# Routed feed-forward layers: slot tiles taken in the order in which they fill, beside the row scatter

## Chip, cores and metric

The kernel runs on one core of one Trainium2 chip. The metric is the device time of one execution in microseconds (us); a lower time is better. The program alternates graph layers and feed-forward layers over 3125 nodes with 256 features each.

## What is computed

Four graph layers and four feed-forward layers (numbered 0 to 3) follow each other. Layers 0, 2 and 3 are mixtures of eight experts in which every token uses its two best experts; these three are "routed". Cut to what matters for one of them:

```python
logits = xn @ Wr + br
top_vals, top_idx = top_k(logits, 2)
w = softmax(top_vals)                 # layer 3: top-2 of a softmax over 8, renormalised
for e in range(8):
    h = act(xn @ W1[e] + b1[e])       # 256 -> 512 (layer 3: 256 -> 256); gelu, relu, gelu
    y += w[:, e] * (h @ W2[e] + b2[e])
```

In layers 2 and 3 the result is added to the tokens. Layer 3's sum also has the tokens' own normalised rows in it.

## The kernel before

**Tiling.** The 3125 tokens lie in 25 token tiles of 128 rows (`TILES`). A token takes two slots, one at each of its two experts. Each expert's slots start at a multiple of 128, so there are at most 56 slot tiles (`SLOT_TILES`), and each slot tile belongs to one expert. A slot holds a record of 258 floats: the normalised row, its gate and the number of the output row.

**Stages of a routed layer**, in program order; every engine runs its part of each stage in order:

- `Project` normalises the rows and computes the logits, and leaves the rows in `dispatch.records` (in `big_a`). In layer 3, `AddOwnNormalised` (VectorE lines 1588 to 1593, ScalarE line 1599) comes next.
- `Route` (VectorE, lines 1883 to 1961) picks two experts per token, computes the gates (ScalarE's exp is line 1867) and, in `place`, every token's two slots (`d.slots`, line 1839), then the expert and the valid rows of each slot tile (1842 to 1846) and the gate table (1953 to 1961).
- `ScatterRows` (GpSimd, line 2349) writes the records to the DRAM tensor `rows_by_slot` with 25 indirect DMAs for the first choice and 25 for the second, one per token tile. Gate and token number are replaced in place between the two (lines 2362 and 2363), and each half is waited for. It is a background stage; `RoutedExperts` joins it.
- `BiasStart` (lines 1991 to 2036) adds the gated second bias to the tokens.
- `RoutedExperts` goes through the 56 slot tiles in the order of their numbers. SP loads the expert's W1 (line 2424, ring of 3 buffers) and the tile's rows (line 2429, ring of 6) after it has waited for `up(j-3)`. TensorE does, in step j, `turn(j+2)` (transposes, line 2450), `up(j+1)` (line 2462) and `down(j)` (line 2473). ScalarE copies b1 (2500) and applies the activation (2508). VectorE copies the turned rows (2520 or 2524), sets output numbers (2535) and multiplies the result by the gate (2541). GpSimd scatters it to `outputs_by_token` (line 2548, ring of 4).
- `Combine` reads both outputs of each token back and adds them.

**What sets the order.** A stage that is not in the background starts on an engine when the other engines have finished all earlier foreground stages and those that it joins (`Core.run`, lines 210 to 216): each engine drains and then raises its stage counter. Since the slot tiles are taken by number, slot tile 0 needs rows from every token tile, and all 50 scatters have landed before SP asks for the first row.

Of the kernel before, what the change touches and what calls it, by code (L numbers as in the profile page):

```python
# [21 lines left out]
P = 128  # L22
# [92 lines left out]
class Core:  # L115


    def __init__(self, nc, ctx, T, out):
# [43 lines left out]
        self.by_slot = nc.dram_tensor("rows_by_slot", [(SLOT_TILES + 1) * P, RECORD], F32, kind="Internal").ap()  # L162
# [1583 lines left out]
class Route(Stage):  # L1746


    def __init__(self, c, logits, kind, dispatch=None):
# [15 lines left out]
        if dispatch is not None:  # L1765
            self.picked, self.total, self.so_far, self.one = (part(T * EXPERTS) for _ in range(4))
            self.count, self.chunks, self.ends, self.start, self.end, self.shift = (part(EXPERTS) for _ in range(6))
            self.chunks_i = part(EXPERTS).bitcast(I32)
            self.slot = part(2 * T)
            self.real, self.trash = part(1), part(1)  # L1770
            self.slot_number, self.begun, self.over = (part(SLOT_TILES) for _ in range(3))
            self.slot_number_i = part(SLOT_TILES).bitcast(I32)
            self.compared = part(SLOT_TILES * EXPERTS).rearrange("p (j e) -> p j e", e=EXPERTS)
# [19 lines left out]
    def gpsimd(self, pool):  # L1793
        c, d = self.c, self.dispatch
        pool.memset(c.earlier[:, :], 1.0).then_inc(self.constants.sem, 1)
        pool.iota(self.slot_number_i, [[P, SLOT_TILES]], base=0, channel_multiplier=1).then_inc(self.constants.sem, 1)
        pool.iota(d.ids, [[P, SLOT_TILES]], base=2 * TILES * P, channel_multiplier=1).then_inc(self.constants.sem, 1)
        pool.iota(d.records_i[:, :, D + 1], [[P, TILES]], base=0, channel_multiplier=1
                  ).then_inc(self.constants.sem, 1)
        pool.iota(d.second_id, [[P, TILES]], base=TILES * P, channel_multiplier=1).then_inc(self.constants.sem, 1)  # L1800
# [4 lines left out]
    def place(self, dve, step):  # L1805
# [4 lines left out]
        step(dve.tensor_copy(self.slot_number, self.slot_number_i))  # L1810
        step(dve.tensor_scalar(self.trash, c.partition, float(SLOT_TILES * P), None, ALU.add))
# [14 lines left out]
        step(dve.tensor_tensor(self.end, self.start, self.count, ALU.add))  # L1826
# [10 lines left out]
        step(dve.tensor_scalar(rest, rest, self.trash, self.real, ALU.subtract, ALU.mult))  # L1837
        step(dve.tensor_scalar(rest, rest, self.trash, None, ALU.add))
        step(dve.tensor_copy(d.slots, self.slot))
        shape = [P, SLOT_TILES, EXPERTS]  # L1840
        for edge, counted in ((self.start, self.begun), (self.end, self.over)):
            step(dve.tensor_tensor(self.compared, self.slot_number.unsqueeze(2).broadcast_to(shape),
                                   edge.unsqueeze(1).broadcast_to(shape), ALU.is_ge))
            step(dve.tensor_reduce(counted, self.compared, AX_X, ALU.add))
        step(dve.tensor_tensor(d.valid, self.begun, self.over, ALU.subtract))
        step(dve.tensor_scalar(d.expert, self.begun, -1.0, None, ALU.add))
        step(dve.tensor_copy(d.records[:, :, D], self.w1))
        step(dve.tensor_copy(d.second_gate, self.w2))
# [14 lines left out]

    def scalar(self, act):
        for n, what in enumerate(self.exps):
            act.wait_ge(self.asked.sem, self.q0 + n + 1)
            act.activation(what, what, ACT.Exp).then_inc(self.answered.sem, 1)

    def vector(self, dve):
# [81 lines left out]
        if self.dispatch is not None:  # L1951
            self.place(dve, step)
        step(dve.tensor_tensor(self.first, self.first, over(self.w1, EXPERTS), ALU.mult))
# [331 lines left out]
class Dispatch:  # L2285


    def __init__(self, c):
        n = [BUCKETS]

        def part(size, dt=I32):
# [4 lines left out]
        self.records = c.big_a[:, 0:TILES * RECORD].rearrange("p (t r) -> p t r", r=RECORD)  # L2296
        self.records_i = c.big_a[:, 0:TILES * RECORD].bitcast(I32).rearrange("p (t r) -> p t r", r=RECORD)
        self.slots = part(2 * TILES)
        self.second_id = part(TILES)
        self.second_gate = part(TILES, F32)  # L2300
        self.expert, self.ids = part(SLOT_TILES), part(SLOT_TILES)
        self.valid = part(SLOT_TILES // 2, F16)
        self.both = [c.big_a[:, k * TILES * D:(k + 1) * TILES * D].rearrange("p (t d) -> p t d", d=D)
                     for k in range(2)]

# [24 lines left out]
class ScatterRows(Stage):  # L2330
# [4 lines left out]
    def __init__(self, c, dispatch):  # L2335
        self.c, self.d = c, dispatch
        self.halves = [(0, 13), (13, TILES)]
        self.scattered = [[c.counter(f"rows_scattered{2 * k + h}", 0) for h in range(2)] for k in range(2)]
        self.s0 = [[self.scattered[k][h].reserve(16 * (hi - lo)) for h, (lo, hi) in enumerate(self.halves)]
                   for k in range(2)]  # L2340
        self.changed = c.counter("records_changed")
        self.n0 = self.changed.reserve(4)

    def gpsimd(self, pool):
        c, d = self.c, self.d

        def scatter(k, h):
            for t in range(*self.halves[h]):
                pool.indirect_dma_start(  # L2349
                    c.by_slot, bass.IndirectOffsetOnAxis(ap=d.slots[:, k * TILES + t:k * TILES + t + 1], axis=0),  # L2350
                    d.records[:, t, :], None).then_inc(self.scattered[k][h].sem, 16)

        def landed(k, h):
            lo, hi = self.halves[h]
            pool.wait_ge(self.scattered[k][h].sem, self.s0[k][h] + 16 * (hi - lo))

        scatter(0, 0)
        scatter(0, 1)
        for h, (lo, hi) in enumerate(self.halves):
# [752 lines left out]
```

## Time and profile before

| | |
|---|---|
| median of 3 runs | 4171.16 us (4170.10 to 4172.76) |
| the profiled execution, its own time | 4180.67 us |
| its span, first to last instruction | 4178.9 us |
| mean granted TensorE clock | 0.853 |
| TensorE busy | 2935.6 us, 70% |
| VectorE, ScalarE, GpSimd busy | 52%, 25%, 33% |

The profile is of one execution. "Idle before" is time in which an engine had nothing to do, with the engine or transfer that ended it. Matmul ends are modelled. A granted clock of 0.50 is the lower of TensorE's two levels (1.2 GHz), 1.00 the higher (2.4 GHz).

### The profile page before, as it was taken

To read this page: it belongs to the slowest core of one execution; us is meant where nothing else is said; L and a number is where in the kernel's file an instruction comes from. 1 tells how busy PE (TensorE), PEld (TensorE's weight loads), DVE (VectorE), ACT (ScalarE), POOL (GpSimd) and SP (SyncE) were. 2 spreads that over 40 slices of the span, in tenths; PEclk is the share of its full clock that TensorE was granted. 3 is DMA by queue.
4 is the path that set the end of the run, shared out by engine and by line. 5 is a ranking of instruction groups with operands and counts; after the bars stand their busy time and mean duration, and the time that the engine had idled before them with its cause. 6 is when DMAs were issued, how large, how long until landed. Compare 5 with 4: busy or idle time off the path is not lost.

```text
span 4178.9 us, 54551 instructions
## 1 busy us (share of the span) xinstructions
PE 2935.6 (70%) x14829; PEld 2121.5 (51%) x14829; DVE 2154.9 (52%) x5297; ACT 1024.7 (25%) x2778; POOL 1384.5 (33%) x1407
## 2 busy tenths in 40 slices
PE   0294488888843977937939899999889319917174
PEld 0152244544432965726927444576668319806163
DVE  7999377777751333066774332344464622234333
ACT  0291223333221322034410233200040103302021
POOL 0477477777604223482001000000101742220422
PEclk9996699999956988967969999999999559957597
DMA  0330244444613654700047100477528226640156
GB/s 15 37 43 3 85 157 162 156 163 152 136 55 132 205 196 152 254 7 22 18 143 239 34 0 0 144 238 224 166 103 274 52 79 200 205 133 24 63 178 198
DMA packets 288364, 505.77 MB, mean 121 GB/s; under 512 B 64398, under 2 KB 161846, under 8 KB 288150
## 3 DMA queue, kind: packets, MB, share of 16 engines
q1 hardware_dynamic: 236454, 399.20, 30.9%
q0 software_dynamic: 51696, 103.76, 8.6%
q8 instruction: 129, 2.11, 0.2%
q14 instruction: 85, 0.70, 0.1%
HBM read 401.44 MB, written 101.37 MB: 120 GB/s over the span
## 4 chain that ended last, share of the span: by engine, by line
PE 64%; DVE 14%; DMA 7%; issue 5%; POOL 4%; ACT 2%; SPq 1%; POOLq 1%; DVEq 1%; ACTq 1%
PE psum L1017 18%; PE psum L1317 11%; PE psum L836 7%; PE psum L845 6%; PE psum L2462 5%; PE psum L2473 4%; DMA arena<-rows_by_slot 4%; PE psum L636 4%; PE psum L2130 3%; POOL rows_by_slot L2349 3%; PE psum L1307 2%; DVE arena L517 1%; DVE big_b L422 1%; PE psum L1105 1%; POOLq L216 1%
## 5 line engine op out<-in xcount | busy, mean ns | idle before, releaser
L1017 PE MATMUL psum<-big_a_rounded,arena_rounded 128*128 128x512 f32 (+1 forms) x3125 | 765.3, 401 | 94.8 <-DMA arena_rounded<-adjacency 94.8
L1017 PEld LDWEIGHTS psum<-big_a_rounded,arena_rounded 128*128 128x128 f32 (+1 forms) x3125 | 576.7, 188 | 243.2 <-issue 99.8
L795 POOL DMA_INDIRECT big_b<-table,edge_row x440 | 452.4, 1028 | 183.5 <-PE psum L845 98.9
L1317 PE MATMUL psum<-w_area,arena 128*128 128x256 f32 (+2 forms) x1400 | 430.3, 444 | 18.9 <-ACT arena L1383 8.6
L836 PE MATMUL psum<-big_b 128*128 128x512 f16 x1320 | 371.6, 392 | 32.3 <-DVE big_b L812 31.2
L810 DVE TENSOR_SCALAR big_b<-big_b,last_in_chunk 128x1600 f16<-128x1600 f16 x440 | 301.1, 684 | 158.4 <-PE psum L845 125.5
L1317 PEld LDWEIGHTS psum<-w_area,arena 128*128 128x128 f32 x1400 | 286.2, 237 | 137.8 <-issue 98.4
L1055 POOL TENSOR_TENSOR big_b<-big_b,w_area 128x256 f32<-128x256 f32 (+1 forms) x75 | 56.8, 793 | 870.9 <-ACT w_area L1046 870.9
L2548 POOL DMA_INDIRECT outputs_by_token<-arena,edge_row x168 | 161.6, 962 | 476.2 <-DVE arena L2541 475.9
L845 PE MATMUL psum<-big_b 128*128 128x256 f32 x880 | 313.7, 440 | 0.0
L2462 PE MATMUL psum<-arena,big_b 128*128 128x128 f32 x2240 | 285.3, 280 | 0.0
L2473 PE MATMUL psum<-big_b,arena 128*128 x1120 | 271.8, 382 | 0.1
L2462 PEld LDWEIGHTS psum<-arena,big_b 128*128 128x128 f32 x2240 | 271.5, 197 | 0.2
L2541 DVE TENSOR_SCALAR arena<-psum,arena 128x256 f32<-128x256 f32 x168 | 81.2, 484 | 368.4 <-PE psum L2473 368.4
L705 POOL DMA_INDIRECT edge_slots<-arena x230 | 235.4, 1024 | 80.0 <-issue 64.0
L666 POOL DMA_INDIRECT edge_slots<-edge_node x161 | 193.8, 1204 | 180.4 <-DMA edge_node<-records_by_pe 132.0
L2508 ACT ACTIVATE arena<-psum,columns 128x128 f32<-128x128 f32 x560 | 162.7, 367 | 349.7 <-PE psum L2462 346.4
L2450 PE MATMUL psum<-ident,arena 128*128 128x128 f32 x336 | 70.8, 294 | 235.8 <-DMA arena<-rows_by_slot 235.1
L636 PE MATMUL psum<-big_a 128*128 128x440 f16 x805 | 152.3, 353 | 116.9 <-DVE big_a L598 116.2
L836 PEld LDWEIGHTS psum<-big_b 128*128 128x128 f16 x1320 | 133.2, 101 | 157.9 <-issue 47.8
L2473 PEld LDWEIGHTS psum<-big_b,arena 128*128 128x128 f32 x1120 | 201.5, 192 | 21.4 <-issue 0.5
L1307 PE MATMUL psum<-ident,arena 128*128 128x128 f32 x550 | 103.9, 317 | 153.6 <-DVE arena L2880 70.0
(410 smaller groups left out, 4437.3 us busy)
## 6 DMA issues: line engine op xcount, KB each, us to landing
arena_rounded<-adjacency SPq DMA_DIRECT2D x250, 384.0 KB, 3.8
big_b<-in_L_ffn_W_dram SPq DMA_DIRECT2D x112, 512.0 KB, 3.8
arena_rounded<-adjacency SPq DMA_DIRECT2D x125, 448.0 KB, 4.3
arena_rounded<-adjacency SPq DMA_DIRECT2D x125, 352.0 KB, 3.5
arena<-rows_by_slot SPq DMA_DIRECT2D x168, 129.0 KB, 3.6
adjacency<-big_b SPq DMA_DIRECT2D x25, 800.0 KB
adjacency<-big_b SPq DMA_DIRECT2D x25, 768.0 KB, 3.7
big_a<-outputs_by_token SPq DMA_DIRECT2D x24, 640.0 KB, 9.0
```

The costliest lines, as they stand in the source:

```text
L636: ins = pe.matmul(c.bank[3 + n][:, 0:CHUNKS], self.scaled[k][n], self.of_chunk[k], start=j == 0, stop=j == BY_PE - 1)
L666: pool.indirect_dma_start(target, bass.IndirectOffsetOnAxis(ap=self.to[:, k:k + 1], axis=0), self.rec[:, 4 * k:4 * k + 4], None).then_inc( ...
L705: pool.indirect_dma_start(target, bass.IndirectOffsetOnAxis(ap=self.ring_to[h][:, k:k + 1], axis=0), self.ring[h][:, 4 * k:4 * k + 4], Non ...
L795: pool.indirect_dma_start(self.rows[:, k % STEP, :], None, c.table, bass.IndirectOffsetOnAxis(ap=c.edge_row[:, k:k + 1], axis=0)).then_inc ...
L810: dve.tensor_scalar(self.of_dst[:, k, :], self.iota16, c.last_in_chunk[:, at], None, ALU.is_equal)
L836: pe.matmul(region[:, 512 * j:512 * (j + 1)], self.of_src[:, k, :], self.of_dst[:, k, 512 * j:512 * (j + 1)], start=False, stop=False, ski ...
L845: pe.matmul(region[:, CUT:CUT + D], self.weighted[:, k, :], self.rows[:, q, :], start=False, stop=False, skip_group_check=True).then_inc(s ...
L1017: ins = pe.matmul(out, left, self.parts[:, s, :], start=s == 0, stop=last, skip_group_check=True)
L1307: ins = pe.transpose(self.turn_bank(u, g)[:, (b % 4) * P:(b % 4 + 1) * P], self.row(i, u, first_row)[:, b * P:(b + 1) * P], c.ident[:, :])
L1317: ins = pe.matmul(bank[:, 0:hi - lo], self.columns[:, u % 2, b * P:(b + 1) * P], self.w[:, b, lo:hi], start=b == 0, stop=b == self.blocks - 1)
L2462: ins = pe.matmul(c.bank[2 + j % 2][:, m * P:(m + 1) * P], self.w1[j % 3][:, b, m * P:(m + 1) * P], self.columns[j % 3][:, b * P:(b + 1) * ...
L2473: ins = pe.matmul(c.bank[4 + j % 4][:, 0:D], self.hidden[j % 2][:, m * P:(m + 1) * P], self.w2[:, bass.ds(e * self.w2_size + m * D, D)], s ...
```

## The change

A slot tile is complete once the token tiles up to some point are scattered. The change sorts the 56 slot tiles by that point and works through them in this order, while the rest of the scatter is still being issued.

- `ScatterRows` has eight groups of token tiles, each with a counter. It issues token tiles 0 to 7 (both choices, 16 DMAs) ahead of the loop. `RoutedExperts.gpsimd` issues one more token tile (2 DMAs) ahead of each of its first 17 output scatters.
- Both choices have records of their own. ScalarE makes the second copy inside `Route` (`copy_rows`), so nothing is replaced in place.
- A new stage `OrderTiles` computes the order on VectorE with two small matmuls. In layer 3, `AddOwnNormalised` moves behind it.
- The j-th tile worked needs token tiles below `tokens_for(j)`; SP waits for those groups alone, and looks up the tile's place with a register load for each tile. Rows are asked for three tiles ahead of the weights; the rings are 8 (rows) and 4 (W1).
- `BiasStart` and the gate table go from the routed layers. `load_ffn` loads all of b2 into every partition (one DMA for sixteen), ScalarE copies the expert's b2 per tile, and VectorE adds it ahead of the gate.

```diff
@@ place
-        step(dve.tensor_scalar(rest, rest, self.trash, self.real, ALU.subtract, ALU.mult))
-        step(dve.tensor_scalar(rest, rest, self.trash, None, ALU.add))
-        step(dve.tensor_copy(d.slots, self.slot))
...
-        step(dve.tensor_copy(d.second_gate, self.w2))
+        step(dve.tensor_tensor(rest, rest, self.trash, ALU.subtract))
+        step(dve.tensor_scalar(rest, rest, self.real, None, ALU.mult))
+        step(dve.tensor_tensor(rest, rest, self.trash, ALU.add))
+        v.mark(dve.tensor_copy(d.slots, self.slot))
+        v.mark(dve.tensor_copy(d.first[:, :, D], self.w1))
+        for rows, lo, hi in d.rest_of_second:
+            v.mark(dve.tensor_copy(rows[:, :, D], self.w2[:, lo:hi]))
+        v.wait(dve)
@@ Route.scalar
+        self.copy_rows(act, 0, 12)
         for n, what in enumerate(self.exps):
             act.wait_ge(self.asked.sem, self.q0 + n + 1)
             act.activation(what, what, ACT.Exp).then_inc(self.answered.sem, 1)
+        self.copy_rows(act, 12, TILES)
@@ ScatterRows
+        self.groups = [(0, 4), (4, 5), (5, 6), (6, 8), (8, 11), (11, 15), (15, 20), (20, TILES)]
+        self.begun = 8
+    def gpsimd(self, pool):
+        for t in range(self.begun):
+            self.scatter(pool, t)
@@ RoutedExperts
+    def tokens_for(self, j):
+        return min((j + EXPERTS + 1) // 2, TILES)
@@ RoutedExperts.sync: load_weights(j), load_rows(j)
+            e = sp.value_load(d.expert[0:1, j:j + 1], min_val=0, max_val=EXPERTS - 1)
+            if j >= W:
+                sp.wait_ge(self.up.sem, self.u0 + j - W + 1)
+            sp.dma_start(self.w1[j % W], ...).then_inc(self.w1_landed[j % W].sem, 16)
...
+            place = sp.value_load(d.order[0:1, j:j + 1], min_val=0, max_val=SLOT_TILES - 1)
+            while seen[0] < len(self.rows.groups) and self.rows.groups[seen[0]][0] < self.tokens_for(j):
+                self.rows.wait_for(sp, seen[0])
+                seen[0] += 1
+            if j >= R:
+                sp.wait_ge(self.weighed.sem, self.g0 + j - R + 1)
+            sp.dma_start(self.row_parts[j % R], tiles[bass.ds(place, 1), :, :]...)
...
+        for j in range(2):
+            load_weights(j)
+        for j in range(ahead):
+            load_rows(j)
         for j in range(SLOT_TILES):
+            if j >= 2:
+                load_weights(j)
+            if j + ahead < SLOT_TILES:
+                load_rows(j + ahead)
@@ RoutedExperts.scalar, vector, gpsimd
+            act.copy(self.step_b2[j % 3], self.b2[:, bass.ds(expert[j % self.ahead] * D, D)])
...
+            v.mark(dve.tensor_tensor(self.y[j % 4], c.bank[4 + j % 4][:, 0:D], self.step_b2[j % 3], ALU.add))
+            v.wait(dve)
+            dve.tensor_scalar(self.y[j % 4], self.y[j % 4], rows[:, D:D + 1], None, ALU.mult)
...
+            if self.rows.begun + j < TILES:
+                self.rows.scatter(pool, self.rows.begun + j)
@@ ffn
+            route = do(Route(c, c.logits, kind, dispatch))
+            scatter = do(ScatterRows(c, dispatch), cleared)
+            do(OrderTiles(c, route))
             if own_too:
                 do(AddOwnNormalised(c, x))
-            do(Route(c, c.logits, kind, dispatch))
-            scattered = do(ScatterRows(c, dispatch), cleared)
-            do(BiasStart(c, b2_copies, b2_diagonal, out, onto))
```

The GpSimd queue in layer 0, from the scatter on, before: 50 row scatters stand in a row (`rows_by_slot`), with the two in-place copies between them, ahead of the output scatters (`outputs_by_token`). "x24" is the same row 24 times more.

```order
L2349 DMA rows_by_slot<-big_a,edge_row 7296x258 [waits scalar_stages_done,vector_stages_done,tensor_stages_done]
L2349 DMA rows_by_slot<-big_a,edge_row 7296x258 x24
L2362 COPY big_a<-edge_row 128x13 [waits rows_scattered0]
L2363 COPY big_a<-edge_row 128x13
L2349 DMA rows_by_slot<-big_a,edge_row 7296x258 [waits records_changed]
L2349 DMA rows_by_slot<-big_a,edge_row 7296x258 x12
```

The same queue at the same place in the changed kernel:

```order
L2378 DMA rows_by_slot<-big_a,edge_row 7424x258 [waits scalar_stages_done,vector_stages_done,tensor_stages_done]
L2378 DMA rows_by_slot<-big_a,edge_row 7424x258 x15
L2378 DMA rows_by_slot<-big_a,edge_row 7424x258 [waits sync_stages_done,vector_stages_done,tensor_stages_done]
L2378 DMA rows_by_slot<-big_a,edge_row 7424x258
L2686 DMA outputs_by_token<-arena,edge_row 13568x256 [waits expert_added]
L2378 DMA rows_by_slot<-big_a,edge_row 7424x258 x2
L2686 DMA outputs_by_token<-arena,edge_row 13568x256 [waits expert_added]
```

Sixteen row scatters stand ahead of the loop; the other 34 now stand two by two ahead of output scatters, and no wait for a landing is left in the queue there.

The SP queue at the start of layer 0's loop, before (per tile: one register load, a weight load, a row load):

```order
L2423 TENSOR_LOAD edge_row [waits loads_landed,scalar_stages_done,gpsimd_stages_done,vector_stages_done,tensor_stages_done]
L2423 ISA x2
L2424 ISA
L2424 DMA big_b<-in_L_ffn_W_dram 128x2x512
L2429 DMA arena<-rows_by_slot 128x258
```

And in the changed kernel, the first two weight loads left out:

```order
L2531 TENSOR_LOAD edge_row
L2531 ISA x2
L2538 ISA [waits rows_scattered0]
L2538 DMA arena<-rows_by_slot 128x258
L2531 TENSOR_LOAD edge_row
L2531 ISA x2
L2538 ISA [waits rows_scattered1]
L2538 DMA arena<-rows_by_slot 128x258
```

The row load has a register load of its own now, and waits for its own group of the scatter in place of the whole stage.

## Rows read from the trace of the kernel before

**Rows 1.** Waits around routed layers 0, 2, 3: us in total, times, longest.

```profile
PE psum L2450 <- DMA arena<-rows_by_slot: 70.9, 7, 64.8
...
PE psum L2450 <- DMA arena<-rows_by_slot: 69.4, 8, 64.0
...
PE psum L2450 <- DMA arena<-rows_by_slot: 94.8, 40, 63.0
```

**Rows 2.** Timeline, layer 0: start, duration, engine, line, operation, [idle before <- releaser].

```profile
1232.50 0.18 DVE L1948 TENSOR_SCALAR arena<-arena 128x25 f32<-128x25 f32 x1 [1.65 <-ACT arena L1867]
...
1240.69 0.19 DVE L1839 CAST edge_row<-arena 128x50 int32<-128x50 f32 x1
...
1245.26 0.37 DVE L1961 TENSOR_TENSOR gates<-arena 128x200 f32<-128x200 f32 x1
...
1246.50 1.16 POOL L2349 DMA_INDIRECT rows_by_slot<-big_a,edge_row  x1 [20.03 <-DVEq L216]
...
1309.85 0.97 POOL L2349 DMA_INDIRECT rows_by_slot<-big_a,edge_row  x1 [0.30 <-issue]
...
1322.02 0.69 PE L2450 MATMUL psum<-ident,arena 128*128 128x128 f32 x2 [64.83 <-DMA arena<-rows_by_slot]
...
1324.80 0.69 PE L2450 MATMUL psum<-ident,arena 128*128 128x128 f32 x2 [2.08 <-DMA arena<-rows_by_slot]
```

**Rows 3.** The chain that ended last, at the end of layer 0's scatter.

```profile
1309.85 2.69 DMA rows_by_slot<-big_a,edge_row
...
1312.62 4.14 POOLq L216
```

**Rows 4.** By line: L2349 in layer 0, L2429 in layers 0 and 3, L2548.

```profile
DMA to landing us min/median/max: 2.4/2.5/3.7
...
DMA to landing us min/median/max: 3.4/3.7/5.6
...
DMA to landing us min/median/max: 2.5/2.7/4.2
...
L2548 POOL DMA_INDIRECT outputs_by_token<-arena,edge_row x56: 958/958/962, 3984.4 to 4136.4; - x56
```

**Rows 5.** Timeline, layers 2 and 3: POOL, SP, DVE and PE around their scatters.

```profile
3370.81 1.18 POOL L2349 DMA_INDIRECT rows_by_slot<-big_a,edge_row  x1 [19.98 <-DVEq L216]
...
3445.50 0.69 PE L2450 MATMUL psum<-ident,arena 128*128 128x128 f32 x2 [63.97 <-DMA arena<-rows_by_slot]
...
3873.28 4.93 DVE L1593 TENSOR_SCALAR x_nodes<-x_nodes,stat_tmp 128x256 f32<-128x256 f32 x15
...
3901.82 1.17 POOL L2349 DMA_INDIRECT rows_by_slot<-big_a,edge_row  x1 [22.17 <-DVEq L216]
...
3972.35 0.41 SPq L2424 DMA_DIRECT2D big_b<-in_L_ffn_w_dram  x1
...
3974.03 0.40 SPq L2424 DMA_DIRECT2D big_b<-in_L_ffn_w_dram  x1
...
3975.49 0.69 PE L2450 MATMUL psum<-ident,arena 128*128 128x128 f32 x2 [62.96 <-DMA arena<-rows_by_slot]
...
4060.58 0.44 PE L2450 MATMUL psum<-ident,arena 128*128 128x128 f32 x2 [0.95 <-DMA arena<-rows_by_slot]
...
4062.62 0.38 PE L2450 MATMUL psum<-ident,arena 128*128 128x128 f32 x2
```

**Rows 6.** Timeline, SP ahead of layer 0: the feed-forward load.

```profile
485.02 7.61 SPq L1524 DMA_DIRECT2D w_area<-in_L_ffn_b_dram  x17
```

**Rows 7.** Stretches: us, busy (count) of PE, PEld, DVE, ACT, POOL, clock, DMA share, GB/s.

```profile
1246.00:1322.00 76.00, 10.55 (x28) 4.75 (x26) 8.79 (x17) 0.62 (x3) 49.44 (x54) 0.50 0.28 99
1345.00:1419.80 74.80, 73.09 (x509) 67.22 (x508) 25.08 (x80) 23.35 (x94) 18.82 (x20) 1.00 0.62 204
```

**Rows 8.** Timeline, two GpSimd indirect DMAs beside busy VectorE, outside the routed layers.

```profile
561.24 1.20 POOL L795 DMA_INDIRECT big_b<-table,edge_row  x1 [0.30 <-issue]
...
3259.05 7.21 POOL L2792 DMA_INDIRECT edge_node<-edge_slots,edge_row  x1 [0.31 <-issue]
```

More of the change, by code:

```diff
@@ L1862, in tensor, with copy_rows @@
                   start=True, stop=True).then_inc(self.pool_sum.sem, 1)
+    def copy_rows(self, act, lo, hi):
+        d = self.dispatch
+        for rows, first, last in d.rest_of_second:
+            low, high = max(lo, first), min(hi, last)
+            if low < high:
+                act.copy(rows[:, low - first:high - first, 0:D], d.first[:, low:high, 0:D])
     def scalar(self, act):
+        if self.dispatch is not None:
+            self.copy_rows(act, 0, 12)
         for n, what in enumerate(self.exps):
@@ L2304, in __init__, with late, record @@
                      for k in range(2)]
+        at = 6500
+        def late(size):
+            nonlocal at
+            at += size
+            return c.arena[:, at - size:at]
+        self.end, self.slot_number, self.begun, self.over = (
+            late(EXPERTS), late(SLOT_TILES), late(SLOT_TILES), late(SLOT_TILES))
+        self.compared = late(SLOT_TILES * EXPERTS).rearrange("p (j e) -> p j e", e=EXPERTS)
+        assert at <= 7168
+    def record(self, k, t):
+        if k == 0:
+            return self.first[:, t, :]
+        for rows, lo, hi in self.rest_of_second:
+            if lo <= t < hi:
+                return rows[:, t - lo, :]
 class ClearSlots(Stage):
@@ L2336, in __init__ @@
         self.c, self.d = c, dispatch
[L2337 to L2342, printed above, removed]
-    def gpsimd(self, pool):
[L2345 to L2359, printed above, removed]
-            landed(0, h)
-            pool.tensor_copy(d.records[:, lo:hi, D], d.second_gate[:, lo:hi]).then_inc(self.changed.sem, 1)
-            pool.tensor_copy(d.records_i[:, lo:hi, D + 1], d.second_id[:, lo:hi]).then_inc(self.changed.sem, 1)
-            pool.wait_ge(self.changed.sem, self.n0 + 2 * h + 2)
-            scatter(1, h)
-        for h in range(2):
-            landed(1, h)
@@ L2388, in __init__ @@
         self.y = [part(D) for _ in range(4)]
-        assert n[0] <= 7168
+        self.step_b2 = [part(D) for _ in range(3)]
+        assert n[0] <= 6500
         self.w2_size = self.M * D
@@ L2392, in __init__ @@
         self.w1 = [c.big_b[:, at + k * 2 * H:at + (k + 1) * 2 * H].rearrange("p (b h) -> p b h", h=H)
-                   for k in range(3)]
+                   for k in range(self.weights)]
         self.step_b1 = [c.cols[:, 32 + 4 * k:32 + 4 * k + self.M] for k in range(2)]
```

195 lines of the change are left out of this document (141 added, 54 removed).

## The prediction

> **What bounds the kernel now.** I read the waits of TensorE first. The longest entry around each routed layer is `turn` (L2450) waiting for a row transfer: 70.9 us in 7 waits, 69.4 in 8, 94.8 in 40 [rows 1]. In each layer one wait of 63.0 to 64.8 us stands out; what is left is 6.1, 5.4 and 31.8 us inside the loops. So there are two questions: what the long wait is made of, and why layer 3's loop waits so often.
>
> The timeline answers the first for layer 0 [rows 2]. The slots are known at 1240.9, the first scatter starts at 1246.50, the fiftieth at 1309.85, and the first `turn` at 1322.02. GpSimd is at work all that time: one scatter takes 0.97 us and the next follows 0.30 later, so 1.27 us each. After the fiftieth, the chain shows 2.69 us until it has landed and then 4.14 us of GpSimd's drain before the stage counter lets SP go [rows 3]; then SP's load and the row transfer of 3.7 us (median, [rows 4]). From the first scatter to the first `turn` it is 75.5 us in layer 0 (1246.50 to 1322.02), 74.7 in layer 2 (3370.81 to 3445.50), 73.7 in layer 3 (3901.82 to 3975.49) [rows 2, 5]. TensorE has only the bias products then: 10.6 of 76.0 us [rows 7].
>
> In the loops of layers 0 and 2 TensorE is the bound: busy 73.09 of 74.80 us in 20 tiles, 3.74 us per tile, clock 1.00 [rows 7]. In layer 3 a tile has half the matmuls. Two tiles without a wait between them start 2.04 us apart (4060.58, 4062.62), but the 56 output scatters go from 3984.4 to 4136.4, 2.76 us per tile [rows 4, 5]. There SP asks for rows only after `up(j-3)`, and the transfer's 2.7 us [rows 4] are longer than what TensorE has left to do.
>
> **The change, part by part.** Let S be the start of the first scatter.
>
> *The route, ahead of S.* The compare steps and the gate table go: slots known at 1240.88, gates done at 1245.63, so 4.75 us less, and 0.45 us come back for the gate copies (0.19 each, issued without waits between) and 0.2 for a third step on the last tile. The handover to GpSimd stays (0.87 us, 1245.63 to 1246.50) [rows 2]. ScalarE's exp needs a table load; VectorE waited 1.65 us for both [rows 2]. In the changed order the table load stands ahead of the wait, behind the row copy, and so only the exp is left: 1.2 us less. The two row copies (12 and 13 tiles) lie beside VectorE's 15 us of routing. Sum: S comes 5.3 us earlier. In layer 3, AddOwnNormalised goes from ahead of the route to behind the order: 4.93 us [rows 5] and two short steps, 5.5 us; S comes 10.8 us earlier.
>
> *From S to the first `turn`.* The first slot tile needs group 0, token tiles 0 to 3, 8 scatters. The eighth starts at S + 1.46 + 6 x 1.27 = S + 9.1. It lands 2.5 us later (median, [rows 4]): S + 11.6. SP waits for that semaphore itself, so the drain of 4.14 us [rows 3] is off the path. With a row transfer of 3.7 us, `turn(0)` is at S + 15.4 in layers 0 and 2. The other branch is OrderTiles: some 15 small steps of 0.15 to 0.4 us and two matmul round trips of 0.6 us, done by S + 4.5 (estimate); with SP's two weight issues and register loads it is ready for rows at S + 7.5, under S + 11.6. What hides the order is thus group 0. In layer 3 AddOwnNormalised adds 5.5: SP is ready at S + 13.5, later than the landing, and with the transfer of 2.7 us `turn(0)` is at S + 16.5. Bounds: a landing never under 2.4 us on one side, 2.5 + 4.14 if the landing as seen by a waiting engine has the drain's time in it, so -0.2 to +4.1 per layer; I take 0, since the chain shows landing and drain apart [rows 3].
>
> Saved ahead of the loops: layer 0: 75.5 + 5.3 - 15.4 = 65.4; layer 2: 74.7 + 5.3 - 15.4 = 64.6; layer 3: 73.7 + 10.8 - 16.5 = 68.0. Together 198.0 us. The bias products need no term: they lay beside the scatter.
>
> The second row comes one scatter pair later (2.5 us), as the second `turn` came 2.8 us after the first [rows 2]; tiles 2 to 5 need token tiles 4 to 7, issued by S + 20, and TensorE takes them from S + 25 on.
>
> *Loops of layers 0 and 2.* TensorE's work per tile is unchanged, 3.74 us. GpSimd has 3 DMAs per tile for 17 tiles: 3 x 1.27 = 3.8 us, 0.07 above TensorE, 1.2 us in all. VectorE waits only for the output four tiles back, so this lies beside. Queued behind a late output scatter are the next two row scatters; token tile 8 + j is first needed by slot tile 7 + 2j, so they have tiles to spare. SP: a register load and two issues took 1.68 us in a row (3972.35 to 3974.03), of which the load is about 0.7 [rows 5]; with two loads a tile is 2.4 us, under 3.74. The row waits inside these loops go: layer 0 had 6.1 us beyond the long one, 2.08 of it the second `turn`, which stays; I take 4 for each layer, 8 together (bounds 0 and 11).
>
> *The b2 add.* ScalarE's copy and VectorE's extra step (at most the 0.5 us of a step that reads PSUM) lie beside TensorE in a 3.74 us tile. Only at the end of a layer is the step on the path: 0.4 us, -1.2 in all.
>
> *Loop of layer 3.* Here the cover is thin. `turn(0)` is t = 0. GpSimd has its drain behind the first 16 scatters, then one pair, and the first output goes at about t = 10.5 (before: 3984.4 - 3975.5 = 8.9). Then 17 tiles go at GpSimd's 3 x 1.26 = 3.8 us, to t = 74.8. VectorE may be four outputs ahead, so y(21) is done near t = 77.5, and 34 tiles remain. With SP as the bound at 2.3 us (estimate: 1.68 and a load of 0.65) they end at t = 155.7; before, the last gate step was at about t = 160. I take 4 us gained. Bounds: TensorE's floor, 34 x 2.04, ends at 147 (13 gained); if TensorE, half idle at a pace of 3.8, falls to the lower clock, and SP needs 2.5, it ends near 166 to 170 (6 to 10 lost).
>
> *Transfers.* Beside the scatter, 17 tiles in layers 0 and 2 move two more tiles of 132 KB each. In the loop 204 GB/s take a DMA share of 0.62, and the scatter alone 99 GB/s a share of 0.28 [rows 7]. Two scatters per 3.74 us are 71 GB/s, a share of about 0.20: 0.82 together, below 1, and weights and rows are asked for two and three tiles ahead. I take 2 us per layer for slower transfers, 4 in all; the upper bound is the third rival. The Trainium skill (DMA: Bandwidth & Descriptors, Issuing engines are not separate DMA queues) says that DMAs of all engines run on the same 16 DMA engines and interleave. That speaks against putting the scatter beside the loop; the sum above already adds the shares, and by the rule alone no other number would come.
>
> *The b2 load.* Ahead of layer 0, SP issues 17 transfers in 7.61 us [rows 6], and the next read waits for them. Fifteen issues of about 0.34 us go, and 1 MB has to land in place of 128 KB (about 5 us at 200 GB/s). I take 2 us gained, bounds 0 and 5. In layers 2 and 3 this lies beside VectorE and GpSimd.
>
> **Sum:** 198.0 + 8 - 1.2 + 4 - 4 + 2 = 206.8 us. The profiled execution took 4180.67 us of its own, so 3973.9 for such a one. The median of the runs shown is 4171.16, 9.5 lower; 4171.2 - 206.8 = 3964.
>
> **The rivals.**
>
> 1. *Layer 3's loop gets a new bound* (SP's second register load, GpSimd's three DMAs, the lower clock) and loses 10 in place of gaining 4: 3978. For it: every tile's cover there is under 1 us. Against it: before, 31.8 us of waits were in this loop, and they go.
> 2. *SP is not the bound there*, as its register load runs ahead of the semaphore wait: the loop ends at 147, 9 better: 3955.
> 3. *The transfers collide.* If the loops of layers 0 and 2 held no more than the 204 GB/s of before [rows 7], a tile beside the scatter (524 + 132 + 131 + 264 KB) would take 5.15 us: 1.4 x 17 x 2 = 48 us, 4012. For it: the share of 0.62 is already high. Against it: the share is not 1, and TensorE was the bound in those rows.
> 4. *The change does not do what it says*: the loop starts only when GpSimd has drained behind all 16 early scatters, S + 20.2 + 2.5 + 4.1 = S + 26.8 for SP's first row, 13 to 15 later in each layer: 4006. Against it: SP's waits, as the order shows them, name only the route's stage and group 0.
> 5. *Slower than before.* GpSimd's indirect DMAs are held while VectorE works in SBUF. One took 7.21 us beside a burst of steps with two SBUF inputs [rows 8]. A layer has 106 indirect DMAs; from S to the last output it took some 75.5 + 9 + 56 x 3.74 = 294 us in layer 0, so GpSimd would cost more than the whole stage did from a mean of 2.8 us per DMA on. At 7.2 + 0.3 the layer takes 795 us, 501 more, and three such layers give about 5670. Against it: beside one-input steps an indirect DMA took 1.20 [rows 8], VectorE pauses for `down` in each tile, and the new add reads PSUM. The Trainium skill (GPSIMD Engine Reference, 1. Specifications) says that GpSimd shares its SBUF interfaces with VectorE and meets contention where VectorE runs a 2-port mode or has two SBUF inputs. The row of 7.21 us agrees for two inputs; the gate step, now from SBUF to SBUF, would by the rule be such a case, and so would AddOwnNormalised.
>
> **How the numbers follow.** Forecast 0.63 (3964, give or take 12 for landing and layer 3); rival 1 0.13, rival 2 0.08, rival 3 0.07, rival 4 0.05, rival 5 0.02; 0.01 for a change that is hidden elsewhere and ends within 0.2%, and 0.01 for other mishaps on the fast side. A difference of 0.2%, 8 us, is about what a measurement of this kernel tells from none. The range 3946 to 3994 takes in the forecast, rivals 1 and 2, and the bounds of the landing (+12), the loops (+8) and the load. Faster 0.97, the same 0.01, slower 0.02.
>
> **What would show it.** Right, if in the changed profile the first `turn` comes 15 to 17 us after the first row scatter in each routed layer; if 16 row scatters stand ahead of the loop and 34 in it, and GpSimd's mean for one stays below 1.1 us; if layers 0 and 2 keep 3.74 us per tile; and if layer 3's output scatters start 3.8 us apart for 17 tiles, then about 2.3. Wrong, if `turn` still waits for rows once per tile, if the row transfers land later than 5 us, or if GpSimd's DMAs grow beside VectorE's steps.

## The result, and the profile after

| | before | changed |
|---|---|---|
| median of 4 runs | 4170.63 us | 3968.82 us |
| range of the runs | 4167.02 to 4172.76 | 3964.48 to 3972.40 |
| ratio (95% interval) | | 0.9517 (0.950 to 0.9533) |
| the profiled execution | 4180.67 us | 3966.89 us |

The changed kernel is 202 us faster by the medians and 213.8 us by the spans of the two profiled executions; the execution profiled before lay 10 us above its median, the one after 2 us below. In a second set of runs, the ratio was 0.9483 (0.947 to 0.9497).

The long wait of TensorE in front of each routed layer answers to [rows 1]. These are the waits around layers 0, 2 and 3 of the changed kernel (engine, tile and line, releaser: us in total, times, longest):

```profile
PE psum L2569 <- DMA arena<-rows_by_slot: 12.4, 2, 11.7
...
PE psum L2569 <- DMA arena<-rows_by_slot: 12.3, 2, 11.7
...
PE psum L2569 <- DMA arena<-rows_by_slot: 14.1, 2, 13.5
```

One wait of 11.7 to 13.5 us stands where one of 63 to 65 stood, and inside each loop a single wait of 0.6 to 0.7 us is left. The timeline of layer 0 shows where the rest of the scatter went; it answers to [rows 2]:

```profile
1238.40 1.02 POOL L2378 DMA_INDIRECT rows_by_slot<-big_a,edge_row  x1 [14.26 <-DVEq L216]
...
1247.37 0.97 POOL L2378 DMA_INDIRECT rows_by_slot<-big_a,edge_row  x1 [0.30 <-issue]
...
1254.87 0.69 PE L2569 MATMUL psum<-ident,arena 128*128 128x128 f32 x2 [11.74 <-DMA arena<-rows_by_slot]
...
1256.23 0.69 PE L2569 MATMUL psum<-ident,arena 128*128 128x128 f32 x2 [0.67 <-DMA arena<-rows_by_slot]
...
1257.58 0.97 POOL L2378 DMA_INDIRECT rows_by_slot<-big_a,edge_row  x1 [0.30 <-issue]
...
1262.63 0.97 POOL L2378 DMA_INDIRECT rows_by_slot<-big_a,edge_row  x1 [4.08 <-issue]
...
1265.24 0.97 POOL L2686 DMA_INDIRECT outputs_by_token<-arena,edge_row  x1 [0.37 <-DVE arena L2677]
```

TensorE turns the first tile (1254.87) before GpSimd has started the sixteenth scatter (1257.58). Two scatters stand ahead of the first output, then two ahead of each, and the last row scatter of this layer starts at 1325.29. By line, the durations on GpSimd and the landings (min/median/max) are, for the row scatter and the output scatter:

```profile
L2378 POOL DMA_INDIRECT rows_by_slot<-big_a,edge_row x147: 954/960/1146, 1238.4 to 3833.2; - x147
...
DMA to landing us min/median/max: 2.4/3.3/5.4
...
L2686 POOL DMA_INDIRECT outputs_by_token<-arena,edge_row x168: 954/958/973, 1265.2 to 3919.8; - x168
```

The stretches of the loops answer to [rows 7] (us; busy and count of PE, PEld, DVE, ACT, POOL; clock, DMA share, GB/s): layer 0 beside the scatter, layer 0 behind it, layer 3 beside the scatter, layer 3 behind it.

```profile
1270.00:1330.00 60.00, 60.00 (x419) 55.90 (x418) 25.00 (x80) 24.95 (x98) 44.79 (x47) 1.00 0.92 300
1345.00:1419.80 74.80, 74.80 (x522) 69.68 (x521) 30.90 (x100) 30.94 (x122) 19.40 (x20) 1.00 0.66 212
3780.00:3836.00 56.00, 42.32 (x243) 35.08 (x241) 20.18 (x64) 18.28 (x72) 42.45 (x45) 0.94 0.80 241
3845.00:3910.00 65.00, 60.30 (x397) 52.62 (x396) 34.74 (x113) 29.11 (x115) 26.73 (x28) 1.00 0.74 221
```

In layer 0 TensorE has no gap even while the DMA engines are busy to 0.92 at 300 GB/s. In layer 3 it is busy 76% beside the scatter and 93% behind it. Between these two stretches of layer 3 its clock falls to the lower level for about 5 us. TensorE first stood idle for 4.34 us (timeline, then stretches as above):

```profile
3839.07 2.08 PE L2582 MATMUL psum<-arena,big_b 128*128 128x128 f32 x8 [4.34 <-DVE arena L2645]
...
3838.00:3840.00 2.00, 0.93 (x4) 0.93 (x5) 1.64 (x6) 0.00 (x0) 1.49 (x2) 0.50 0.35 119
3840.00:3842.00 2.00, 2.00 (x9) 1.82 (x8) 0.69 (x3) 0.73 (x3) 1.38 (x2) 0.50 0.55 143
```

Cut at the same instructions, the two traces give this budget (us; "route" is VectorE's first step of `Route`, in layer 3 before the change of `AddOwnNormalised`; "next" is SP's first load of `Combine`):

| stretch | predicted | layer 0 | layer 2 | layer 3 |
|---|---|---|---|---|
| start to the first route (b2 load) | -2 | 1225.35 to 1223.01: -2.3 | | |
| route to first scatter | -5.3, layer 3 -10.8 | 21.15 to 15.39: -5.8 | 21.14 to 15.39: -5.8 | 28.85 to 17.53: -11.3 |
| first scatter to first `turn` | -60.1, -59.3, -57.2 | 75.52 to 16.47: -59.1 | 74.69 to 16.36: -58.3 | 73.67 to 18.25: -55.4 |
| first `turn` to last output | -1.6, -1.6, -3.6 | 221.24 to 213.31: -7.9 | 220.73 to 214.36: -6.4 | 160.92 to 153.06: -7.9 |
| last output to next | 0 | 7.22 to 10.03: +2.8 | 7.22 to 10.03: +2.8 | 7.22 to 10.03: +2.8 |

What is left, -2.0, lies in the graph layers between layers 0 and 2. The last line was in no part of the prediction. The chain of waits shows what it is, ahead of `Combine` in layer 0 (start, us, what); first before the change, where no row of it was shown:

```profile
1543.26 2.41 DMA outputs_by_token<-arena,edge_row
...
1545.78 4.62 POOLq L216
```

and then in the changed kernel:

```profile
1468.18 2.43 DMA outputs_by_token<-arena,edge_row
...
1470.72 7.40 POOLq L216
```

The last output has landed after 2.4 us in both. GpSimd's drain at the end of the stage (L216) then takes 7.40 in place of 4.62 us, and SP may read the outputs only after it. Before, 56 indirect DMAs had been issued since the drain ahead of it; in the changed kernel it is 34 row scatters and 56 outputs, 90. And 50 scatters gave 4.14 [rows 3].

### The profile page after: what moved, and what is told of

It is laid out like the page before. It is cut to its first block, busy times and chain, and to the rows that moved or that the text cites. A ratio compares the mean times of both kernels' runs of the same rounds, so it can differ in the third digit from the quotient of the medians.

```text
span 3965.1 us, 55697 instructions
## 1 busy us (share of the span) xinstructions
PE 2902.4 (73%) x14757; PEld 2115.9 (53%) x14757; DVE 2177.5 (55%) x5453; ACT 1092.5 (28%) x2949; POOL 1384.8 (35%) x1395
## 4 chain that ended last, share of the span: by engine, by line
PE 70%; DVE 14%; issue 5%; DMA 4%; POOL 2%; ACT 2%; POOLq 1%; SPq 1%; DVEq 1%; ACTq 1%
PE psum L1017 19%; PE psum L1317 12%; PE psum L836 7%; PE psum L2582 6%; PE psum L845 6%; PE psum L2593 6%; PE psum L636 4%; PE psum L2139 4%; PE psum L1307 3%; DVE arena L517 1%; DVE big_b L422 1%; PE psum L1105 1%; POOLq L216 1%; POOL rows_by_slot L2378 1%; PE psum L2569 1%
## 5 line engine op out<-in xcount | busy, mean ns | idle before, releaser
L836 PE MATMUL psum<-big_b 128*128 128x512 f16 x1320 | 371.5, 392 | 29.2 <-DVE big_b L812 28.1
L2582 PE MATMUL psum<-arena,big_b 128*128 128x128 f32 x2240 | 287.7, 281 | 21.5 <-issue 10.9
L2582 PEld LDWEIGHTS psum<-arena,big_b 128*128 128x128 f32 x2240 | 271.5, 197 | 27.5 <-issue 15.2
L705 POOL DMA_INDIRECT edge_slots<-arena x230 | 236.0, 1026 | 80.0 <-issue 64.0
L2675 DVE TENSOR_TENSOR arena<-psum,arena 128x256 f32<-128x256 f32 x168 | 71.3, 425 | 334.4 <-PE psum L2593 317.5
L1307 PE MATMUL psum<-ident,arena 128*128 128x128 f32 x550 | 103.6, 317 | 153.5 <-DVE arena L3018 64.8
L836 PEld LDWEIGHTS psum<-big_b 128*128 128x128 f16 x1320 | 133.1, 101 | 154.7 <-issue 44.7
L869 ACT COPY big_b<-psum 128x512 f32<-128x512 f32 x150 | 78.2, 594 | 444.6 <-PE psum L845 444.6
```

The lines of the kernel that those rows point to most:

```text
L705: pool.indirect_dma_start(target, bass.IndirectOffsetOnAxis(ap=self.ring_to[h][:, k:k + 1], axis=0), self.ring[h][:, 4 * k:4 * k + 4], Non ...
L836: pe.matmul(region[:, 512 * j:512 * (j + 1)], self.of_src[:, k, :], self.of_dst[:, k, 512 * j:512 * (j + 1)], start=False, stop=False, ski ...
L1307: ins = pe.transpose(self.turn_bank(u, g)[:, (b % 4) * P:(b % 4 + 1) * P], self.row(i, u, first_row)[:, b * P:(b + 1) * P], c.ident[:, :])
L2582: ins = pe.matmul(c.bank[2 + j % 2][:, m * P:(m + 1) * P], self.w1[k][:, b, m * P:(m + 1) * P], self.columns[j % 3][:, b * P:(b + 1) * P], ...
```

## Experiments

All ratios are to the kernel before, run in the same set; its median there was 4180 to 4182 us and in the first result 4170.6. So medians of different sets can lie some 10 us apart for no reason in the kernel, and stretches of the traces are the better measure. "First scatter to next" below is the sum, over the three routed layers, of the time from the first row scatter to SP's first load of `Combine`; in the two traces of the changed kernel it is 661.9 and 663.3 us. The changed kernel itself, once more:

> The changed kernel once more, as the anchor for the runs beside it: 0.952 of the kernel before, about 3969 to 3980.

Measured: 3964.7 us, 0.9483 (0.947 to 0.9497).

**e1: the change without the overlap.**

```diff
-        self.begun = 8
+        self.begun = TILES
@@ RoutedExperts.sync
-        seen = [0]
+        for g in range(len(self.rows.groups)):
+            self.rows.wait_for(sp, g)
+        seen = [len(self.rows.groups)]
```

> All 25 token tiles are scattered ahead of the loop and SP waits for all eight groups before its first weight load; order, rings, second bias and route stay as changed. If the gain is the overlap: the fiftieth scatter starts at S + 63.7, lands 2.7 later, the first turn is at about S + 71 in place of S + 16.4, 54.5 more in each layer. Given back: layer 3's first 17 outputs then go at 2.2 us per tile and not 3.64 (-24), and the drain at the end of each layer falls from 7.4 to 4.6 (-8 in all). Together +131: 4100. Rival (the gain is mostly the direct semaphore waits, the earlier row requests and the shorter route, and the overlap adds little): under 4020.

Measured: 4105.5 us, 0.9821 (0.9803 to 0.9839). The first turns came at S + 72.2, 71.4 and 70.5. Layer 3 took 138.2 us from the first turn to the last output, in place of 153.1, and the last drains are back at the length that belongs to 56 indirect DMAs:

```profile
1514.27 2.43 DMA outputs_by_token<-arena,edge_row
...
1516.82 4.63 POOLq L216
```

So the overlap itself is worth 137 to 141 us by the medians, 127 to 141 by the two ratios of the changed kernel. First scatter to next is 801.5 us here, 139.6 above the changed kernel's first trace. The other 65 to 77 come with the rest of the change and stay without it. By the two traces they are the route (23), 3.3 us per layer from first scatter to first turn (10; SP's direct wait in place of the drain, less its longer start), the loops of layers 0 and 2 (15), layer 3's loop, which is 23 us shorter with no scatter beside it, and the b2 load (2).

**e2: all scatters ahead, tiles still taken as their groups land.** Only `self.begun = TILES`.

> All 50 row scatters stand ahead of the first output scatter on GpSimd, but SP still waits group by group. The first turn stays at S + 16.4. The first output can only go after the fiftieth scatter, its landing and the drain, at about S + 71 in place of S + 26.8; VectorE has four result buffers, so TensorE stops after some five tiles until then. Layers 0 and 2: last output at S + 71 + 51 x 3.68 = S + 259, 29 later each; layer 3: 10 later; final drains 2.8 shorter each (-8). Together +60: 4029. Rival (the result buffers don't bind, so interleaving the scatters costs and does not save): about 3935, since layer 3's first tiles are no longer paced by GpSimd.

Measured: 4033.8 us, 0.9644 (0.9622 to 0.9666). `turn` started as early as in the changed kernel (S + 16.9), but the first output went at S + 68.7. TensorE ran ahead and then stood in the middle of layer 0:

```profile
1286.81 0.38 PE L2569 MATMUL psum<-ident,arena 128*128 128x128 f32 x2
1313.63 3.78 PE L2582 MATMUL psum<-arena,big_b 128*128 128x128 f32 x16 [26.44 <-DVE arena L2649]
```

VectorE stood still for 31.0 us, to 1312.13; the first output scatter had gone at 1309.63, so this is when the first of the four result buffers came free. The columns of the next tile come behind it on VectorE. So the order of the tiles is not enough: the row scatters have to be dealt out between the outputs on GpSimd's one queue.

**e3: extra drains where GpSimd is idle.**

```diff
@@ RoutedExperts.gpsimd
                 self.y[j % 4], None).then_inc(self.returned[j % 4].sem, 16)
+            if j in (20, 34, 46):
+                pool.drain()
```

> GpSimd also drains behind output scatters 20, 34 and 46 of each routed layer, where it is idle over 1 us per tile. Theory: a drain takes 0.082 us for each indirect DMA issued since the last one, on top of their landing (1.27 us for 16, 4.14 for 50, 4.62 for 56, 7.40 for 90). Nine are left for the last drain: 0.74 in place of 7.40, 6.7 less per layer, 20 in all: 3949. Rival 1 (the length has to do with the landing of the last ones, or is fixed): 3969, the final drain stays at 7.4. Rival 2 (a drain in the loop holds up the outputs, and TensorE behind them): above 3969.

Measured: 3944.5 us, 0.9433 (0.9418 to 0.9449); and again in the set of e10:

> The three drains of e3 once more, as the anchor for e10 and e11: ratio 0.943, about 3944.

Measured: 3944.2 us, 0.9437 (0.9419 to 0.9455). In the second trace, layer 2, nine indirect DMAs are left for the last drain:

```profile
3511.41 0.79 POOLq L216
```

Last output to next is 3.4 us in place of 10.0 in each layer, 19.8 in all, and first scatter to next is 642.5 and 644.6 us, 17 to 21 below the changed kernel's. The whole can't say it as sharply: the ratios of e3 lie 0.005 below that of the changed kernel's second set and 0.008 below its first, 19 to 35 us, and 7 to 10 us of this lie in the graph layer ahead of layer 0, which is shorter in e3's traces with the same code. One number in the expectation was misread: the "1.27 us for 16" is a piece that the chain of waits puts between two of the early scatters, as long as one more scatter and its gap (0.97 + 0.30); it is not the length of the drain behind the sixteen. The other lengths stand: 8 or 9 DMAs 0.71 and 0.79 (e11, e3), 50 4.14, 56 4.62, 90 7.40. From 9 to 90 that is 6.61 / 81 = 0.082 us for each, and 0.79 + 47 x 0.082 gives 4.6 for 56. Drains of other stages in the changed kernel's trace fit too: 2.08 us behind 25, 6.57 behind 80 and 6.65 behind 81. One does not: behind the 230 indirect DMAs of L705 the drain takes 1.95 us (at 471.78). So the rule is shown for 8 to 90, and why it fails there is open.

**e6: the same drains in the kernel before.**

> The kernel before, with GpSimd drains behind output scatters 20, 34 and 46 only. Theory (0.082 us of drain per indirect DMA since the last drain): the drain at the end of each routed layer falls from 4.62 to 0.74, 3.9 per layer, 11.6 in all, ratio 0.9972 to the kernel before. The drain behind the 50 row scatters stays at 4.1. Rival (the effect belongs to the changed kernel's mixed queue): no change.

Measured: 4167.9 us, 0.9968 (0.9955 to 0.9981). The last drain of layer 0:

```profile
1544.26 2.40 DMA outputs_by_token<-arena,edge_row
...
1546.77 0.79 POOLq L216
```

Nine DMAs, 0.79 us again, in another kernel: the length goes by the count, not by the mixed queue. The three drains are 11.5 us shorter together; in this trace 4.9 of that is lost again in layer 3's loop, which takes 165.8 us from the first turn to the last output, against 160.9 in the trace before.

**e4: rows asked for with the weights.** `ahead = 0` in place of 3.

> Rows are asked for with the weights of the same tile (0 tiles ahead, not 3); the rings stay 4 and 8. A row load then follows up(j-4) and has three tiles' time (6.1 us in layer 3) for a transfer of 2.4 to 3.5 us. Theory A (the ring of 4 is what removed the row waits of layer 3's loop): within 5 us of 3969, layer 3's last 38 outputs stay under 2.25 us apart. Theory B (asking three tiles ahead removed them): layer 3 goes back towards 2.76 us per tile, 38 x 0.5 = 19 more there and some 8 in layers 0 and 2: 3990 to 3996.

Measured: 3968.9 us, 0.9498 (0.9481 to 0.9514), against 0.9517 and 0.9483 for the changed kernel: no difference that can be told. From first turn to last output the three layers took 217.1, 214.7 and 155.1 us, 6 more in all than in the changed kernel's trace. The whole hides these 6 us, as the graph layer ahead of layer 0 is 10 us shorter in e4's trace, with the same code. In layer 3's loop, behind the first turn, `turn` waited for rows 21 times, little each time:

```profile
PE psum L2569 <- DMA arena<-rows_by_slot: 12.4, 21, 2.2
```

**e9: as e4, and three W1 buffers as before.** `self.ring, self.weights = 8, 3`.

> Rows are asked for with the weights of the same tile, as in e4, and the W1 ring is 3 again, as in the kernel before. Each row load then follows up(j-3), not up(j-4), two tiles' time ahead. Theory (the fourth W1 buffer is what removed the row waits in the loops): layer 3's last 38 outputs go back from 2.18 towards the 2.76 us of before, 22 more; layers 0 and 2 from 3.68 to 3.77 per tile, some 4 more each: about 3995. Rival (the second register load of SP, or something else, sets layer 3's pace, whatever the ring): within 5 us of the changed kernel.

Measured: 4004.7 us, 0.9575 (0.9556 to 0.9594): 36 us above e4, and more than was expected. First turn to last output is 225.2, 224.4 and 170.3 us in the three layers, 8 to 10 above e4 in layers 0 and 2 and 15 in layer 3, and in layer 3 `turn` waits 46 times, the first of them ahead of the loop (12.9):

```profile
PE psum L2569 <- DMA arena<-rows_by_slot: 50.4, 46, 12.9
```

So with rows asked for beside their weights, the fourth W1 buffer is worth 33 us (by these stretches) to 36: SP's queue stands still at the wait for a W1 buffer, and a row load behind it stands too. Asking three tiles ahead is worth some 6 us once the fourth buffer is there. Whether asking ahead would do by itself, with three buffers, was not tried; so the two are not told apart in full.

**e5: one W1 load ahead of the first rows.**

```diff
-        for j in range(2):
-            load_weights(j)
-        for j in range(ahead):
+        load_weights(0)
+        load_rows(0)
+        load_weights(1)
+        for j in range(1, ahead):
             load_rows(j)
```

> SP issues the second tile's W1 behind the first row load, not ahead of it. Theory (the two W1 loads of 512 KB each, issued at S + 6.5, slow the landing of the first group, 5.14 us in the changed kernel against 2.69 before): the eighth scatter lands in 3 to 3.5 us, the first turn comes at S + 14.7 in layers 0 and 2, and 4 to 6 us go in all against the changed kernel. Rival (the landing is longer because 16 scatters are in flight behind it): the landing stays near 5, no change within 2 us.

Measured: 3966.7 us, 0.9501 (0.9486 to 0.9516), no change that can be told. Yet the mechanism is there. The chain of layer 0 in the changed kernel and then in e5:

```profile
1247.37 5.14 DMA rows_by_slot<-big_a,edge_row
...
1253.83 2.35 DMA arena<-rows_by_slot
```

```profile
1247.69 3.55 DMA rows_by_slot<-big_a,edge_row
...
1253.98 4.52 DMA arena<-rows_by_slot
```

The eighth scatter lands 1.6 us sooner without the second W1 load beside it, and the first turn comes at S + 15.1, 14.7 and 16.3. But now the second tile's rows stand behind that W1 load and take 4.52 us; the second turn waits 4.04 us, and first turn to last output is 217.4 in place of 213 to 214.

**e8: the scatters dealt out thinner, with e3's drains.** Two ahead of each of the first four outputs, then one ahead of each.

```diff
@@ ScatterRows
-        self.groups = [(0, 4), (4, 5), (5, 6), (6, 8), (8, 11), (11, 15), (15, 20), (20, TILES)]
+        self.groups = [(0, 4), (4, 5), (5, 6), (6, 8), (8, 10), (10, 12), (12, 14), (14, 16),
+                       (16, 19), (19, 22), (22, TILES)]
@@ RoutedExperts.gpsimd
-            if self.rows.begun + j < TILES:
-                self.rows.scatter(pool, self.rows.begun + j)
+            for n in (range(16 + 2 * j, 18 + 2 * j) if j < 4 else range(20 + j, min(21 + j, 2 * TILES))):
+                self.rows.one(pool, n)
```

> With the three drains of e3, and the row scatters spread thinner: two ahead of each of the first 4 outputs, then one ahead of each output until the fiftieth, with smaller groups so that each slot tile's rows are still scattered in time. Theory: in layer 3 GpSimd sets the pace while it has three DMAs per output (3.64 to 3.83 us per tile against TensorE's 2.1). With two it is 2.55 us per tile for twice as many: outputs 0 to 34 take about 4 x 3.8 + 30 x 2.55 = 92, the last 21 take 2.15 each, 137 in place of 142 to 144, so 6 us less than e3 (3944.5) in layer 3, layers 0 and 2 the same: 3938. Rival (rows then arrive too late for their tiles, and TensorE waits for them): above 3945, with row waits in layer 3 after the first ten tiles.

Measured: 3942.9 us, 0.9435 (0.9422 to 0.9447), the same as e3. In layer 3 the outputs do follow 2.5 us apart, but the drain behind output 20 now falls where GpSimd has no slack, and one gap is 7.7 us. First output to last is 142.3 us, against 142.5 and 144.2 in e3's two traces.

**e10: ScalarE's register loads two at a time.** e3, and `self.ahead = 2` in place of 8.

> e3, and ScalarE loads its expert registers two at a time, not eight. In layer 3 a load of eight holds ScalarE for about 3.3 us against a tile of 2.04 to 2.3 us, six times on TensorE's path. Theory: loads of two (0.8 us) fit beside a tile, and layer 3's last 38 tiles lose 1 to 1.5 us per former load: 4 to 7 us less than e3. Layers 0 and 2 have 3.7 us tiles and gain 0 to 3. Rival (the loads run ahead of need, or splitting them costs more in sum): no change within 2 us, or up to 4 slower.

Measured: 3946.2 us, 0.9438 (0.9421 to 0.9455): the rival. From the first scatter to the last output layer 3 takes 170.3 us, against 170.7 and 171.6 in e3. ScalarE's pauses were beside something else that bounds.

**e11: thinner scatters, loads of two, drains behind outputs 37 and 47.**

> e8's thinner spread of the scatters, register loads of two as in e10, and the drains behind output scatters 37 and 47 only. In e8, GpSimd is bound until output 34 of layer 3, and the drain behind output 20 held the outputs up by 5.2 us. Theory: those 5 us go, and with e10's 4 to 7 and e8's 2 it ends at 3944 - 13: 3931 (3927 to 3936). Rival (the drain behind output 37, over 70 indirect DMAs, 5.8 us and the landing, holds TensorE up through the four result buffers): 3938 or more, with an output gap of over 8 us after output 37 of layer 3 that is not caught up.

Measured: 3945.0 us, 0.9431 (0.9412 to 0.945). First scatter to last output in layer 3 is 165.8 us, against 171.6 in e3's second trace, and 170.7 in its first, so the 5 to 6 us are there, and the output gaps after 37 (7.9, then 1.3 five times) are caught up. The whole doesn't show it: in this trace the graph layer ahead of layer 0, whose code is the same, ended 7 us later than in e3's. It is not settled which of the two is faster.

**What bounds layer 3's loop** is seen in SP's queue of the changed kernel (timeline, layer 3):

```profile
3854.68 0.41 SPq L2527 DMA_DIRECT2D big_b<-in_L_ffn_w_dram  x1
3855.85 0.34 SPq L2538 DMA_DIRECT2D arena<-rows_by_slot  x1
3857.06 0.41 SPq L2527 DMA_DIRECT2D big_b<-in_L_ffn_w_dram  x1
3858.25 0.34 SPq L2538 DMA_DIRECT2D arena<-rows_by_slot  x1
3859.37 0.41 SPq L2527 DMA_DIRECT2D big_b<-in_L_ffn_w_dram  x1
3861.10 0.34 SPq L2538 DMA_DIRECT2D arena<-rows_by_slot  x1
```

From 3845 to 3905 the view of SP's waits is empty. SP only loads registers and issues, and 28 row loads in a row (3838.86 to 3907.05) are 2.44 us apart, over TensorE's 2.04 [rows 5]. The same holds in e1, where the outputs are 2.37 us apart with no scatter beside them. This is read, not tested: no kernel here took SP's second register load away.

## Why the prediction was right, and where it was off

The forecast was 3964 with a range of 3946 to 3994; the median is 3968.8. The main mechanism held: the overlap gives about 140 us (e1). That the sum came so near is in part luck, as misses of 10.8 us one way and 17.7 the other cancel. By its steps:

- *Ahead of the first scatter*: 5.3 and 10.8 forecast, 5.8 and 11.3 measured. The compare steps, the gate table and ScalarE's table load went as counted.
- *First scatter to first `turn`*: 60.1, 59.3 and 57.2 forecast, 59.1, 58.3 and 55.4 measured. The sum hides two errors that cancel in part and leave 1 us in layer 0. The eighth scatter's landing was taken as 2.5 us and took 5.14; the row transfer was taken as 3.7 and took some 2.2. In layer 3 the first row is asked for at S + 14.4, as in layers 0 and 2, so AddOwnNormalised did not hold it up; its transfer, taken as 2.7, took 3.8. The landing was priced from scatters that ran with nothing beside them, but SP now issues two W1 loads of 512 KB at 1244.9, in the middle of it. e5 shows the share of one of the two: 1.6 us. That the other one makes the rest is not shown. The rule cited ahead, from the Trainium skill (DMA: Bandwidth & Descriptors, Issuing engines are not separate DMA queues), agrees with that row: GpSimd's scatter pays for SP's loads. It was used only as a reason for a larger DMA share, where it cost nothing.
- *The loops of layers 0 and 2*: 1.6 each forecast (4 for row waits, less 2 for transfers and 0.4 for the b2 add), 7.9 and 6.4 measured. Nothing was lost to slower transfers: the DMA share rose to 0.92 where 0.82 was worked out, and TensorE still had no gap. Behind the scatter a tile takes 3.68 us, before it was 3.77. All row waits but the second are gone, which gives 5.4 and 4.8 us; what gives the rest is not shown.
- *The loop of layer 3*: 3.6 forecast, 7.9 measured. GpSimd paced the first tiles at 3.8 us as worked out. The lower clock, which the prediction had only in its worst case, did come, but for about 5 us: 0.50 from 3838 to 3842, behind the idle 4.34 us. Eight matmuls of L2582 took 2.08 us there and 1.24 at 3843.07. Then 38 outputs took 2.18 us each (82.9 us), by catching up a backlog; SP's pace of 2.3 was an estimate and is 2.44. e1 prices GpSimd's pace here at 15 us (153.1 less 138.2).
- *Why the rows come in time*: the prediction let the row waits go and put this to the earlier requests. e4 shows that the earlier requests are not needed once there are four W1 buffers, and e9 that without both the waits are back. The fourth buffer is in the change as a ring size, and the prediction gave it no term.
- *The step that failed*: "so the drain of 4.14 us [rows 3] is off the path". That drain is, but part of it comes back in the one at the end of the layer, which no term had: it grew from 4.62 to 7.40 us in each layer, 8.4 us in all. The numbers to see it by were in the trace before: 50 scatters drained in 4.14 us, 56 outputs in 4.62.
- *The rivals*: In layer 3 SP seems to have become the bound, as rival 1 named it, but at a price that left a gain; rival 2, SP not the bound, does not fit the same rows. Both are read from SP's queue and not tested. GpSimd was not held by VectorE (rival 5). Its row scatters took 0.960 us in the median and 1.146 at most. The rule of the Trainium skill that it leaned on (GPSIMD Engine Reference, 1. Specifications) would have had the new SBUF-to-SBUF gate step as a case of contention; no run here shows a cost of it on GpSimd. The row of 7.21 us [rows 8] is weaker evidence for that rule than the prediction made it: VectorE's burst, L1613, runs from 3255.46 on, and the two indirect DMAs ahead, at 3256.13 and 3257.51, took 1.08 and 1.24 us beside it. The loop didn't wait for the drain of the sixteen (rival 4). The transfers fitted (rival 3): 60 us at 300 GB/s without a gap on TensorE.

By the spans, the gain of 213.8 is the 206.8 forecast, less 8.4 for the drains, less 2.4 up to the first turns (195.6 where 198.0 was worked out), plus 15.4 in the loops (22.2 where 6.8 was), 0.3 at the b2 load and 2.0 in the graph layers. By the medians it is 201.8. Of the 12 us between them, 10 lie in the profiled execution before and 2 in the one after; of where, nothing is known.

## What to carry over

When a producer's last step gates a consumer through a barrier, look for an order in which the consumer's first pieces need only the first part, and then deal the producer's remaining issues out between the consumer's on the shared queue; putting them all ahead gave back a third of the gain here (e2). Count what is issued since the last drain on a queue that a stage ends on: a drain put where the engine is idle took the largest and cheapest remaining piece (20 us for two lines, and of use in the old kernel too; none of the later versions is measurably faster). And when waits vanish, find out which of several loosened limits did it (here a fourth W1 buffer or the earlier requests) before giving one of them the credit.

## What was not expected of the hardware

- GpSimd's drain behind indirect DMAs that have all landed takes 0.08 us for each one issued since the last drain, between 8 and 90 of them: 0.79 for 9 and 4.62 for 56 in kernels with and without the change, 7.40 for 90 in the changed one. One drain, behind 230, took only 1.95.
- The scatter of 128 rows is issued at the same 0.96 us whether the DMA engines are busy to 0.28 or 0.92; only its landing grows, from 2.5 to 3.3 us in the median.
- The graph layer ahead of layer 0 has the same code in all kernels here. The last matmul group of L836 in it starts 631 to 644 us after the first, by the kernel, and the two traces of e3 agree within 0.2 us, those of the changed kernel within 3. So a difference of under 10 us between two kernels can lie where neither differs; a stage's own stretch in the trace is the better measure then.
